# State-space weights, parameters and first rows loaded in the end of block 0, first statistics ahead of the weight splits, block ends in another order

### Which function is being tuned?

```python
x = x + 0.5 * ffn(layernorm(x))        # block 0: x is 4096 x 256
x = x + mamba(layernorm(x))            # the state-space part
x = x + 0.5 * ffn(layernorm(x))        # block 1

def layer(x):                          # one of two layers of ffn
    h = shift_token(x)
    q, k, v = split(h @ wqkv)          # l2norm, rotary, windows of 128
    x = x + local_attention(q, k, v) @ wo
    h = layernorm(shift_token(x)) * lg + lb
    a, g = split(h @ w1 + b1)          # 256 -> 2 x 682
    return x + (a * gelu(g)) @ w2 + b2

def mamba(x):
    h = (x - mu) * rsqrt(var + 1e-6) * ln_w + ln_b
    z, xs, B, C, dt = split(h @ W_in)
    y = scan(silu(xs), rope(silu(B)), rope(silu(C)), softplus(dt + dt_bias), -exp(A_log))
    y = (y + silu(xs) * D) * silu(z)
    return x + (y * rsqrt(mean(y * y) + 1e-6) * rms_w) @ W_out
```

### What was edited?

The loads of the state-space part move into a function `state_parameters`, which SyncE calls in the end of block 0, between the last residual load and the last stores; its waits on the block's buffers go along, and the wait on `out_stored` becomes one for the ninth store. The small parameters get a buffer of their own, `m_small`. ScalarE waits for the last store of x2 before it writes there. VectorE takes the first statistics ahead of the two weight splits. At the end of both blocks TensorE transposes the second half and does two of its hidden chunks before the second down product of the first half, and ScalarE, VectorE and GpSimd take their operations in an order to go with that.

```diff
@@ -172,6 +172,7 @@
         zero4 = sb("zero4", [P, QW])
         bc_sb = sb("bc_sb", [P, QW, 2 * D_STATE])
         h_shift = sb("h_shift", [P, QW])
+        m_small = sb("m_small", [P, MSMALL])
         out_stats = sb("out_stats", [P, QW, 6])
 
         QK = ps("QK", 1024)
@@ -190,7 +191,7 @@
         w_in = [a[:].rearrange("p k n -> p (k n)")[:, 0:KT * D_IN].rearrange("p (k n) -> p k n", k=KT) for a in wqkv]
         w_out_raw, w_out = wo_raw, wo
         tri, after, ones = u_shift[:, 0, :], u_shift[:, 1, :], u_shift[:, 2, :]
-        mp = small[:, 0:MSMALL]
+        mp = m_small[:]
         mh, mhf = [a[:, 0:QW, :].rearrange("p s (k t) -> p s k t", k=KT) for a in gg], hTf
         hm = x2[:].rearrange("p a t c -> p (a t) c")
         xo = x1[:]
@@ -314,6 +315,37 @@
                     with sp.Else():
                         sp.dma_start(x1s[0:1, h, 0], x1[P - 1:P, QW - 1, P:DIM]).then_inc(done, 16)
 
+            def state_parameters():
+                src = t["m_in"]
+                if blocks:
+
+                    for name, per in (("wqkv_ready", 1), ("rest_ready", 3)):
+                        sp.wait_ge(S[name], START + 2 * per)
+                    sp.wait_ge(S["k_ready"], START + 65)
+                    sp.wait_ge(S["xT_lo"], START + 66)
+                    sp.wait_ge(S["v_proj"], START + 65)
+                    for h in range(2):
+                        sp.wait_ge(S[f"out_stored{h}"], START + 16 * 9)
+                    for j in range(QW):
+                        sp.wait_ge(S[f"u_loaded{j}"], START + 32 * 17)
+                        sp.wait_ge(S[f"rope_loaded{j}"], START + 16 * 17)
+                sp.dma_start(w_in_raw, t["w_in"].rearrange("(k p) n -> p k n", p=P)).then_inc(S["m_par"], 16)
+                sp.dma_start(w_out_raw[:], t["w_out"].rearrange("(k p) n -> p k n", p=P)).then_inc(S["m_par"], 16)
+                for dst, name in ((tri, "tri"), (after, "after"), (ones, "ones")):
+                    sp.dma_start(dst, t[name]).then_inc(S["m_par"], 16)
+                for o, name in ((DTB, "dt_bias"), (NEGA, "A_log"), (DSKIP, "D")):
+                    sp.dma_start(m_small[:, o:o + NH], t[name].rearrange("(a n) -> a n", a=1).to_broadcast([P, NH])).then_inc(S["m_par"], 16)
+                with nc.allow_non_contiguous_dma("parameters laid along partitions, once"):
+                    for o, n, name in ((LNW, KT, "m_ln_w"), (LNBM, KT, "m_ln_b"), (RMSW, OT, "rms_w")):
+                        sp.dma_start(m_small[:, o:o + n], t[name].rearrange("(k p) -> p k", p=P)).then_inc(S["m_par"], 16)
+
+                def load_first():
+                    sp.dma_start(u_in[:], rowtiles(src, 0, QW)).then_inc(S["m_loaded"], 16)
+                    sp.dma_start(rope_raw[:].rearrange("p w a b c -> p w (a b c)")[:, :, 0:2 * D_STATE],
+                                 t["m_rope"][0:QUAD, :].rearrange("(t p) c -> p t c", p=P)).then_inc(S["m_tab"], 16)
+
+                load_first()
+
             def stack(b):
                 if b:
                     for name, per in (("wqkv_ready", 1), ("rest_ready", 3)):
@@ -410,6 +442,8 @@
                 shift_x1(last, 1)
                 next_window(last, QW - 1)
                 residual_half(last, 1)
+                if b == 0 and mix:
+                    state_parameters()
                 store_half(last, 0)
                 store_half(last, 1)
                 for h in range(2):
@@ -419,34 +453,9 @@
             def state_space():
                 src = t["m_in"]
                 if blocks:
-
-                    for name, per in (("wqkv_ready", 1), ("rest_ready", 3)):
...
                     sp.wait_ge(S["w2_out"], START + 64)
                     for h in range(2):
                         sp.wait_ge(S[f"out_stored{h}"], START + 16 * 16)
-                    for j in range(QW):
-                        sp.wait_ge(S[f"u_loaded{j}"], START + 32 * 17)
...
                 sp.wait_ge(S["m_hn"], START + 2)
                 sp.dma_start(u_in[:], rowtiles(src, QUAD, QW)).then_inc(S["m_loaded"], 16)
                 sp.wait_ge(S["m_out"], START + 1)
@@ -609,14 +619,19 @@
                 f = 2 * (16 * b + last)
                 down_chunks(f - 1, 1)
                 out_project(w - 1)
-                for h in range(2):
-                    transpose_hidden(f + h)
-                    for c in range(3):
-                        hidden_chunk(f + h, c)
-                    for c in range(3, HC):
-                        hidden_chunk(f + h, c)
-                    down_chunks(f + h, 0)
-                    down_chunks(f + h, 1)
+                transpose_hidden(f)
+                for c in range(HC):
+                    hidden_chunk(f, c)
+                down_chunks(f, 0)
+                pe.wait_ge(S["gf_done"], START + 6 * f + 4)
+                transpose_hidden(f + 1)
+                hidden_chunk(f + 1, 0)
+                hidden_chunk(f + 1, 1)
+                down_chunks(f, 1)
+                for c in range(2, HC):
+                    hidden_chunk(f + 1, c)
+                down_chunks(f + 1, 0)
+                down_chunks(f + 1, 1)
 
             def step(b, i, j, ffn):
 
@@ -1061,9 +1076,11 @@
                     if h == 0:
                         act.wait_ge(S["x1_done"], START + 64 * b + 4 * TRIPS)
                     hidden_in(f + h)
-                    for c in range(HC):
+                    gelu(f + h, 0)
+                    for c in range(1, HC):
                         gelu(f + h, c)
-                        gg_high(f + h, c)
+                        gg_high(f + h, c - 1)
+                    gg_high(f + h, HC - 1)
 
             def state_space():
                 A = nc.scalar.activation
@@ -1071,15 +1088,15 @@
 
                 A(w_in[0], w_in_raw, ACT.Copy)
                 for c in range(OT):
-                    A(w_out[0][:, c, :], w_out_raw[:, c, :], ACT.Copy, scale=small[:, RMSW + c:RMSW + c + 1])
-                A(small[:, NEGA:NEGA + NH], small[:, NEGA:NEGA + NH], ACT.Exp).then_inc(S["m_par_done"], 1)
+                    A(w_out[0][:, c, :], w_out_raw[:, c, :], ACT.Copy, scale=m_small[:, RMSW + c:RMSW + c + 1])
+                A(m_small[:, NEGA:NEGA + NH], m_small[:, NEGA:NEGA + NH], ACT.Exp).then_inc(S["m_par_done"], 1)
 
                 def h_part(w, dst, done):
                     act.wait_ge(S["m_hT_psum"], START + w + 1)
                     act.wait_ge(S["m_hT"], START + w)
                     for k in range(KT):
                         ins = A(dst[:, k, 0:P], SC[0][:, k * P:(k + 1) * P], ACT.Identity,
-                                bias=small[:, LNBM + k:LNBM + k + 1], scale=small[:, LNW + k:LNW + k + 1])
+                                bias=m_small[:, LNBM + k:LNBM + k + 1], scale=m_small[:, LNW + k:LNW + k + 1])
                     if done:
                         ins.then_inc(S[done], 1)
 
@@ -1169,6 +1186,9 @@
                         h_part(w, mhf, None)
                         h_part(w, mh[0][:, (j + 3) % QW], "m_hT_hi")
 
+                if blocks:
+                    for h in range(2):
+                        act.wait_ge(S[f"u_stored{h}"], START + 16 * 24)
                 input_norms(0, 0)
                 for j in (1, 2, 3):
                     step(-1, j)
@@ -1454,14 +1474,18 @@
                 dve.wait_ge(S["bias_added"], START + f)
                 residual1(w, QW - 1)
                 hidden_low(f)
-                for c in range(HC):
+                for c in range(4):
                     gate(f, c)
                 norm_stats(b, last, 1)
+                gate(f, 4)
                 normalise(f + 1, 1)
-                for part in range(2):
-                    residual2(f, 0, part)
+                gate(f, 5)
+                residual2(f, 0, 0)
                 hidden_low(f + 1)
-                for c in range(HC):
+                gate(f + 1, 0)
+                gate(f + 1, 1)
+                residual2(f, 0, 1)
+                for c in range(2, HC):
                     gate(f + 1, c)
                 for part in range(2):
                     residual2(f + 1, 1, part)
@@ -1612,11 +1636,12 @@
                 for nme in late:
                     dve.sem_inc(S[nme], START)
                 dve.wait_ge(S["m_par_done"], START + 1)
-                V_.tensor_scalar(small[:, NEGA:NEGA + NH], small[:, NEGA:NEGA + NH], -1.0, None, ALU.mult)
+                V_.tensor_scalar(m_small[:, NEGA:NEGA + NH], m_small[:, NEGA:NEGA + NH], -1.0, None, ALU.mult)
                 V_.memset(state, 0.0).then_inc(S["m_state"], 1)
+                input_stats(0)
                 T(w_in[1], w_in_raw, w_in[0].bitcast(F32), ALU.subtract)
                 for c in range(OT):
-                    ins = V_.scalar_tensor_tensor(w_out[1][:, c, :], w_out_raw[:, c, :], small[:, RMSW + c:RMSW + c + 1],
+                    ins = V_.scalar_tensor_tensor(w_out[1][:, c, :], w_out_raw[:, c, :], m_small[:, RMSW + c:RMSW + c + 1],
```

(8 more changed lines are left out.)

### What does the profiler show before the change?

The page is one execution under the profiler, slowest core; times in us unless marked ns, Lnnn a source line. Parts: engine busy times, 40 slices in busy tenths (PEclk is TensorE's granted clock), DMA queues, the critical chain, the costliest instruction groups (busy, mean ns, idle before and its releaser), DMA issues.

```text
span 3240.7 us, 75444 instructions
## 1 busy us (share of the span) xinstructions
PE 2986.9 (92%) x22928; PEld 2578.0 (80%) x22928; DVE 2405.0 (74%) x7440; ACT 2231.3 (69%) x5268; POOL 1881.0 (58%) x2028
## 2 busy tenths in 40 slices
PE   1899999999999999949999959999999999999998
PEld 1788888888888888836666647888888888888887
DVE  3777777777777777638989867777777777777774
ACT  1577777777777777634444437777777777777774
POOL 1556666656566666635656645666666556666665
PEclk9999999999999999979999979999999999999999
DMA  6201111101111111111111131111111111111111
GB/s 191 69 27 36 36 36 39 40 28 36 36 36 36 36 39 42 37 58 36 34 47 36 43 129 44 40 36 36 36 36 36 36 36 36 36 36 36 36 36 46
DMA packets 182267, 143.64 MB, mean 44 GB/s; under 512 B 27571, under 2 KB 178886, under 8 KB 182214
## 3 DMA queue, kind: packets, MB, share of 16 engines
q1 hardware_dynamic: 175824, 142.19, 14.0%
q10 hardware_dynamic: 6390, 0.81, 0.2%
HBM read 88.41 MB, written 46.14 MB: 42 GB/s over the span
## 4 chain that ended last, share of the span: by engine, by line
PE 74%; DVE 8%; ACT 7%; issue 6%; DMA 2%; SPq 1%; POOL 1%; DVEq 0%; ACTq 0%; POOLq 0%; PEldq 0%
PE QK L501 15%; PE TP L501 9%; PE SC L501 8%; PE OB L667 8%; PE VB L501 6%; PE OB L501 5%; PE SC L635 4%; PE SC L643 3%; PE TP L635 3%; PE TP L643 3%; ACT pT L989 2%; PE SC L778 1%; ACT gl L962 1%; DVE o_sb L1379 1%; ACT probs L982 1%
## 5 line engine op out<-in xcount | busy, mean ns | idle before, releaser
L982 ACT ACTIVATE probs<-probs,neg_maxima 128x256 f32<-128x256 f32 x1024 | 506.8, 497 | 39.2 <-DVE neg_maxima L1329 37.7
L1841 POOL TENSOR_TENSOR gg_lo<-gf,gg_hi 128x256 fp32r<-128x256 f32 x320 | 235.3, 735 | 313.5 <-ACT gg_hi L969 312.2
L1304 DVE SCALAR_TENSOR_TENSOR gf<-SC,small,gl 128x256 f32<-128x256 f32 x256 | 117.9, 478 | 289.5 <-ACT gl L962 288.2
L501 PE MATMUL SC<-hT_hi,w_hi 128*128 128x256 f32 x1024 | 292.7, 286 | 5.8 <-DVE hT_lo L1296 5.8
L501 PE MATMUL SC<-hT_hi,w_lo 128*128 128x256 f32 x1024 | 286.6, 280 | 0.0
L501 PE MATMUL SC<-hT_lo,w_hi 128*128 128x256 f32 x1024 | 286.5, 280 | 0.0
L667 PE MATMUL OB<-pT,V 128*64 128x128 f32 x4096 | 253.2, 277 | 24.4 <-ACT pT L989 24.4
L1807 POOL TENSOR_TENSOR inv_norm<-sq_sums_clipped,halfpow 128x8 f32<-128x8 f32 x130 | 214.8, 1652 | 100.4 <-DVE sq_sums_clipped L1261 98.2
L942 ACT ACTIVATE V<-TP 128x512 f32<-128x512 f32 x130 | 77.7, 598 | 274.2 <-PE TP L501 274.2
L667 PEld LDWEIGHTS OB<-pT,V 128*64 128x64 f32 x4096 | 222.3, 137 | 48.7 <-ACT pT L989 40.7
L969 ACT ACTIVATE gg_hi<-gf 128x256 fp32r<-128x256 f32 (+1 forms) x384 | 158.3, 412 | 103.5 <-DVE gf L1304 103.5
(11 more groups left out here) (271 smaller groups left out, 10788.9 us busy)
## 6 DMA issues: line engine op xcount, KB each, us to landing
u_in<-u_dram SPq DMA_DIRECT2D x136, 128.0 KB, 2.1
u_dram<-x SPq DMA_DIRECT2D x64, 256.0 KB, 2.1
u_shift<-u_dram SPq DMA_DIRECT2D x136, 64.0 KB, 2.4
rope_raw<-in_rope SPq DMA_DIRECT2D x136, 64.0 KB, 2.1
xres<-in_x SPq DMA_DIRECT2D x32, 256.0 KB, 2.6
mid<-xres SPq DMA_DIRECT2D x32, 256.0 KB, 2.2
xres<-mid SPq DMA_DIRECT2D x32, 256.0 KB, 2.6
out<-xres SPq DMA_DIRECT2D x32, 256.0 KB, 2.1
```

The costliest lines, as they stand in the source:

```text
L501: ins = nc.tensor.matmul(out, left[a], right[c], start=(first and n == 0), stop=(last and n == 2))
L982: ins = nc.scalar.activation(probs[:, hp, hh, :], probs[:, hp, hh, :], ACT.Exp, bias=neg_maxima[:, h:h + 1], scale=-1.0, accum_out=rowsum[ ...
L1841: G.tensor_tensor(gg[1][:, c, :], gf[:, c % 2, :], gg[0][:, c, :].bitcast(F32), ALU.subtract).then_inc(S["gg_ready"], 1)
```

### What were the times without the change?

| | us |
|---|---|
| median of 3 runs | 3239.09 |
| lowest, highest | 3238.17, 3242.04 |
| the profiled execution's own time | 3242.5 |
| its span in the trace | 3240.7 |
| PE busy | 2986.9 (92%) |
| DVE busy | 2405.0 (74%) |
| ACT busy | 2231.3 (69%) |
| POOL busy | 1881.0 (58%) |
| chain that ended last: PE / DVE / ACT / issue / DMA | 74% / 8% / 7% / 6% / 2% |

### What did the forecast say?

Nothing was taken as throughput-bound where the change acts: every engine waits on one chain between block 0 and the state-space part. 3239.1 - 19.2 (chain) - 0.6 (block ends) = 3219.3 us, range 3214.5 to 3224.0.

### Did it help?

The edit saved 0.55% of the run time.

| | before | changed |
|---|---|---|
| median | 3240.01 (4 runs) | 3222.28 (4 runs) |
| lowest, highest | 3238.17, 3242.04 | 3216.94, 3223.88 |
| the profiled execution's own time | 3242.5 | 3223.88 |
| its span in the trace | 3240.7 | 3222.1 |
| mean granted clock | 0.974 | 0.976 |

The ratio is 0.9945, with a 95% interval from 0.9933 to 0.9958: 17.7 us, or 0.55%, faster. The prediction was 3219.3 us with a range from 3214.5 to 3224.0, so the time lies in the range, 3.0 us above the point.

A forecast was written before the change was run, and what follows sets the result against it.

The forecast's parts named there:

- The chain is 12.0 us, so 19.2 us go.: Last residual of block 0 to the end of GpSimd's roots: 31.2 us of waits become 12.0, so 19.2 us go.
- copies, table load and exponential: ScalarE's part of the chain into the state-space part, after block 0's last residual: forecast at 5.9 us.
- 0.2 us of waiting: Some 0.2 us of semaphores, added to the other terms of the 12.0 us chain into the state-space part.
- The splits, 3.9 us, run beside the roots: Start of the state-space part: VectorE's weight splits, 3.9 us, overlap GpSimd's roots; statistics and roots together take 5.9 us.
- ScalarE's copies still can't begin before the residual, because VectorE raises the semaphores.: Entry of the state-space part: weight copies wait for block 0's last residual, as VectorE raises m_* semaphores only on entering.
- 0.3 us gained at each end, 1 to 2 us either way from the granted clock.: New order at both block ends: 0.3 us gained at each, 0.6 in all, with 1 to 2 us either way.
- the 1386 foreseen: End of block 0: TensorE's hidden chunks can begin at about 1386 instead of 1389.61.
- The strongest way to be slower: Moved loads gain nothing, second down product's 3.3 us added at both ends: 3245.7 us; slower by over 0.2% had chance 0.02.

### Why was the prediction right, and where it missed?

**The main cause.** Between block 0 and the state-space part every engine stood on one chain, in which the loads of weights and parameters were issued only after the last result was stored. With the loads issued in the end of block 0, ScalarE's copies of the weights start with the last residual (0.06 us behind its start) and not 16.3 us behind it. With nothing but the loads put back behind the store, the copies came 16.0 us behind it again and the kernel took 3234.3 us, for 3222.28 with the change and about 3239 before. The loads are 16 of the 18.0 us by which the chain became shorter; by the medians, which spread more, they are 12 to 14 of 17.7 us.

**"The chain is 12.0 us, so 19.2 us go."** The chain from the last residual's end to the end of GpSimd's roots went from 31.24 to 13.24 us: 18.0 us gone, for 19.2 predicted. Its terms: copies, table load and exponential took 5.86 us, as forecast, and began 0.6 us before the residual ended, where 0.2 us of waiting had been added. Statistics took 1.7 us.

**"The splits, 3.9 us, run beside the roots" at no cost.** This term was mis-sized. The roots took 6.3 us beside the splits, for 3.9 us alone, because GpSimd's first operation, 128x4 numbers, took 2.31 us and not 0.20: it started at 1411.20, while VectorE's large split ran from 1411.03, and ended at 1413.51, 0.07 us behind that split. With the splits held back until the roots were done it took 0.20 us and the roots 3.9 us; with the statistics behind the splits again it took 0.20 us too, and the roots ended 1.7 us later, counted from ScalarE's first copy. So the reordering of the statistics was worth 1.7 us. The Trainium skill says in "SBUF — State Buffer", section "SBUF: two separate sides", that VectorE and GpSimd share a port pair which whoever starts first holds for its whole instruction; a VectorE operation with two inputs in SBUF takes it against a GpSimd operation that reads SBUF. The trace agrees: the split has two inputs in SBUF, and GpSimd was held until the split's end, 2.1 us.

**"ScalarE's copies still can't begin before the residual, because VectorE raises the semaphores."** Right: with the one semaphore that ScalarE waits for raised at the head of the kernel, the copies began 3.2 us ahead of the residual. They began with it and not behind its end, because VectorE raises semaphores while the residual runs. But the gain of the earlier copies was 0.7 us, since VectorE takes until 3.7 us behind the residual's end to raise the other 48, which had been hidden behind ScalarE.

**"0.3 us gained at each end, 1 to 2 us either way from the granted clock."** The sign was wrong in general. From the first statistics after the shifted rows to the end of the last residual the new order took 23.9 to 24.4 us in ten ends of five kernels, and the old order 23.2 to 23.4 us in three ends of four: 0.9 us worse at each end, so 1.8 us lost where 0.6 were to be gained, a little more than the 2 us of the bound. The hidden chunks did begin at 1386.8, near the 1386 foreseen, but TensorE came back to work at the same time as before (1384.3), with transposes and a wait of 1.4 us instead of 16 products in a row, and stood at half clock (1.2 GHz) for 6.8 us, for 3.4 us with the old order. At block 0 the second down product gained 1.55 us by its new place (1.89 us for 3.44), but the transposes and the first 24 hidden products, now at half clock, took 5.92 us for 3.52, and TensorE came back 0.24 us later behind the statistics. Of the pair of traces that stand behind the result, the kernel before had the fourth end, 25.5 us, in which half clock lasted 10.2 us; hence +1.1 us at block 0 and -1.3 us at block 1 there, together the 0.2 us gained that put this pair within the bound by luck. With the old order put back the kernel took 3218.94 us, lower than the change by 3.3 us. In the traces the two ends differ by 1.7 us, and 2.8 us more lie in a stretch of the same code; the medians' difference is not clear of the interval.

**The sum.** Predicted 19.8 us, measured 17.7 us. In the chain the roots were 2.3 us longer than foreseen (2.1 of them in that first operation), while copies and statistics were 1.1 us earlier and shorter; that is 1.2 of the 2.1 us. The rest is the ends and the spread between executions, which was 7 us in the changed kernel. That the time lies in the range owes something to its width: the chain (1.2 us) and the ends (0.6 us of gain forecast, where 0.9 us of loss each is typical) both missed to the same side. An estimate from the traces, 18.0 us less twice 0.9, is 16.2 us; the medians of the two kernels gave 17.7 in one comparison, and 3238.5 us, the kernel before beside the experiments, less 3222.3 gives 16.2.

The strongest way to be slower, that a wait of the moved loads is met only at the block's end, did not come about: the loads were issued from 1380.63 on, 23 us before the last residual; the last of them was issued by 1387.49.

### What carries over to other kernels?

At a seam between two parts, look for the work that stands behind the last store only because of its place in a queue: a load whose buffers come free earlier can be issued there, and here 16 us of store, issue and landing went for a place in SyncE's program and a buffer of its own for the small parameters. When two engines' operations are put side by side, add the time for which a small GpSimd operation can be held by a large VectorE one, which is up to the whole of the latter. When work is reordered so that an engine "starts earlier", ask whether it comes back to work earlier at all, and in how dense a stretch, for the clock is part of the price.

### What did the runs show of the hardware?

- VectorE and GpSimd held each other up in both directions. A 128x4 addition on GpSimd took 2.31 us beside a 128x2192 subtraction on VectorE (0.20 us alone), in each of the five traces in which the two met. A 128x128 tensor_scalar on VectorE took 0.74 us beside a 128x256 subtraction on GpSimd that had started 0.07 us earlier (0.33 us alone), while that one took 0.72 us, as it does elsewhere. In each case the later one lost.
- At three block ends, after 4.3 to 4.5 us without a product, TensorE's granted clock was 0.50 when it resumed. It was back at full 3.4 us later where 16 products followed each other, 6.8 us later where four transposes, a gap of 1.4 us and products followed, and once 10.2 us later with the first of these orders. (Read from windows of 1 us: a mean clock of 0.83 in one is half clock for 0.34 us of it.)
- Raising 48 semaphores one by one took VectorE 4.4 us, one every 0.093 us. The first ones went out while its last operation still ran (0.7 us); the other 3.8 us the profile shows as idle time with the releaser "issue".
- Stretches of the same code differed by some us from trace to trace. Of some 1760 us from the first projection of the state-space part to the end of block 1, the four traces at a granted clock of 0.97 took 1761.2 to 1762.5 us, the four at 0.98 1759.4 to 1760.8 us.
